# Seven products inside four of seven gate/up products, one weight ring, and sums of h on GpSimd

### What does this kernel compute?

```python
q, k, v = x @ Wq.T + bq, x @ Wk.T + bk, x @ Wv.T + bv     # width 64
S = sigmoid(decay) * S + v_t k_t^T                         # scan over the tokens
o_t = S @ q_t
x = layernorm(x + (x + o @ Wo.T + bo))
gate, up = x @ (w_gate / 127).T, x @ (w_up / 127).T        # int weights, hidden 3072
h = silu(gate) * up
x = layernorm(x + h @ (w_down / 127).T)
```

### Which lines change?

From the third chunk (chunk 2) on, products 2, 3, 4 and 5 of each gate/up block ("leaf" products) are split once more into seven, each inner product with 8 matmuls of 128 columns instead of a share in 32 matmuls with 256. Products 1, 6 and 7 ("z") stay as they were and are put between the steps of the leaf products. Every inner product goes to one of PSUM banks 2 to 5; it is copied (4 in a block, ScalarE) or added (24 in a block, VectorE) to SBUF before the next inner product uses that bank. The inner sums of the weights are made in chunk 1 by VectorE and GpSimd, written to a new DRAM scratch, and loaded at 3584 columns a leaf product, against 2048 before. The inner sums of x1 are made in the down round. One ring of 15360 columns holds all weights. GpSimd makes the four sums of h, which VectorE made before, and the down products go in another order, the first one partly between the last leaf steps.

```diff
+CAP = 15360
...
+LEAF = (5, 2, 3, 4)
+ZPR = (1, 6, 7)
+LPR = (1, 2, 6, 5, 7, 3, 4)
+LROLE = (0, 1, 0, 2, 0, 2, 0)
+LQUAD = (0, 0, 1, 3, 3, 1, 2)
+LDEP = {1: 0, 4: 3, 5: 2}
+LFIRST = (0, 2, 3, 6)
+LW = {1: (0, 512), 2: (256, 512), 4: (1024, 256), 5: (1536, 256), 6: (2048, 256), 7: (2560, 256), 3: (3072, 256)}
...
+ZAT = (11, 13, 15, 17, 19, 21, 23, 25, 27, 29, 31, 33, 35, 36, 38, 40, 42, 44, 46, 48, 48)
+NEXT_AT = (2, 3, 4, 5, 6, 7, 8)
+DOWN_AT = (2, 4, 6, 8, 10, 11, 12)
...
+PRD = (1, 5, 2, 6, 7, 4, 3)
...
+    wlf_s = nc.dram_tensor("wlf_s", [NJ, 4, 128, 3584], F16, kind="Internal").ap()
...
+            S = lambda q: STG(k)[:, q * 512:(q + 1) * 512].rearrange("p (d c) -> p d c", c=256)
+            step(e.tensor_tensor(S(0), M(1, 0), M(1, 1), ALU.add))
+            step(e.tensor_tensor(S(2), M(0, 0), M(1, 0), ALU.subtract))
+            settle()
+            step(e.tensor_tensor(S(1), S(0), M(0, 0), ALU.subtract))
+            settle()
+            e.tensor_tensor(S(3), M(0, 1), S(1), ALU.subtract).then_inc(done, 1)
...
+            def z_halves(c, ph, b, h0, h1):
+                nb = b - NB2
+                for h in range(h0, h1):
+                    zi, kd, uu, ku = h // 16, (h // 8) % 2, (h // 4) % 2, h % 4
+                    i = ITEM["z", nb, zi]
+                    if h % 8 == 0:
+                        if kd == 0:
+                            landed(e, i)
+                        if b == blocks(c, 0)[0][0] and kd == 0:
+                            operand_done(e, c, ZPR[zi], 1)
+                        if zi > 0:
+                            e.wait_ge(a_z, 6 * nb + 2 * zi - 2 + kd + 1)
+                        elif b == blocks(c, ph)[0][0]:
+                            bank_after_down(e, (c - 1) * 2 + ph - 1, kd)
+                        else:
+                            e.wait_ge(a_z, 6 * (nb - 1) + 4 + kd + 1)
+                    wo = OFF[i] + kd * 1024 + uu * 512 + ku * 128
+                    xo = CAP + zi * 1024 + ku * 256
+                    for xi in range(2):
+                        x = wreg[:, xo + xi * 3072:xo + xi * 3072 + 256]
+                        ins = e.matmul(PB[kd][:, uu * 256:(uu + 1) * 256], wreg[:, wo:wo + 128],
+                                       x.bitcast(BF16) if xi else x,
+                                       start=(zi == 0 and h % 8 == 0 and xi == 0),
+                                       stop=(h % 8 == 7 and xi == 1), skip_group_check=zi > 0)
+                    if h % 8 == 7:
+                        ins.then_inc(p_z, 1)
...
+            def lf_step(c, ph, b, l, s):
+                nb = b - NB2
+                W, p, q = 4 * nb + l, LEAF[l], LPR[s]
+                i = ITEM["lf", nb, l]
+                if s == 0:
+                    landed(e, i)
+                    if b == blocks(c, 0)[0][0]:
+                        operand_done(e, c, p, "c")
+                used = last_leaf(LBANK(W, s), 4 * (blocks(c, ph)[0][0] - NB2), W, s)
+                if used is None:
+                    bank_after_down(e, (c - 1) * 2 + ph - 1, LBANK(W, s))
+                else:
+                    lf_evacuated(e, *used)
+                bank = PB[LBANK(W, s)]
+                for kd in range(2):
+                    for k2 in range(2):
+                        wo = OFF[i] + LW[q][0] + kd * LW[q][1] + k2 * 128
+                        xo = LX[p] + (q - 1) * 256 + k2 * 128
+                        for xi, xsrc in ((0, x1H), (1, x1L)):
+                            opens = s in (0, 1, 3)
+                            ins = e.matmul(bank[:, kd * 128:(kd + 1) * 128], wreg[:, wo:wo + 128],
+                                           xsrc[:, xo:xo + 128],
+                                           start=(opens and kd == 0 and k2 == 0 and xi == 0),
+                                           stop=(kd == 1 and k2 == 1 and xi == 1), skip_group_check=not opens)
+                ins.then_inc(p_lf, 1)
...
+            def slot2(c, ph, bs, j, k):
+                b = bs[j][0]
+                for t in (2 * k, 2 * k + 1):
+                    l, s = t // 7, t % 7
+                    if l < 3:
+                        z_halves(c, ph, b, ZAT[t - 1] if t else 8, ZAT[t])
+                    elif j < 2:
+                        z_halves(c, ph, bs[j + 1][0], NEXT_AT[s - 1] if s else 0, NEXT_AT[s])
+                    else:
+                        dn2_part(c, ph, 0, DOWN_AT[s - 1] if s else 0, DOWN_AT[s])
+                    lf_step(c, ph, b, l, s)
...
+            def lf_add(b, l, s):
+                nb = b - NB2
+                e.wait_ge(p_lf, 28 * nb + 7 * l + s + 1)
+                if l == 0:
+                    e.wait_ge(a_lf, 4 * nb + {1: 1, 4: 3, 5: 2}[s])
+                elif s == 0:
+                    if l == 2:
+                        e.wait_ge(v_x, 2 * nb + 1)
+                    else:
+                        e.wait_ge(a_z, 6 * nb + {1: 2, 3: 6}[l])
+                        if l == 3:
+                            e.wait_ge(v_x, 2 * nb + 2)
+                elif s in LDEP:
+                    e.wait_ge(v_lf, 24 * nb + 3 + 7 * (l - 1) + LDEP[s] + 1)
+                d = quad(LDST(b, l), s)
+                e.tensor_tensor(d, LOUT(4 * nb + l, s), d, ALU.add).then_inc(v_lf, 1)
...
+            def x5_first(b):
+                nb = b - NB2
+                e.wait_ge(a_z, 6 * nb + 4)
+                e.wait_ge(a_lf, 4 * nb + 4)
+                e.wait_ge(v_lf, 24 * nb + 3)
+                e.tensor_tensor(R1P(b), R1P(b), X5P, ALU.add).then_inc(v_x, 1)
...
+                e.tensor_tensor(RP, SP_, X5P, ALU.add).then_inc(v_x, 1)
...
+            def h2(b, q):
+                e.wait_ge(a_sg, b * 4 + q + 1)
+                g = (E1G(b, 512), R1G(b, 512), WS(R2G, 512), WS(S21G, 512))[q]
+                t = (E1U(b, 512), R1U(b, 512), WS(R2U, 512), WS(H21, 512))[q]
+                e.scalar_tensor_tensor(t, t, float(QSC * HSC), g, ALU.mult, ALU.mult).then_inc(v_h, 1)
...
+                    x5_first(b)
+                for t in (2 * k, 2 * k + 1):
+                    l, s = t // 7, t % 7
+                    if t == 21:
+                        x5_second(c, b)
+                    if l > 0 or s not in LFIRST:
+                        lf_add(b, l, s)
+                if k == 1 and j > 0:
+                    h2(b - 1, 3)
+                if k == 8:
+                    h2(b, 0)
+                if k == 12:
+                    h2(b, 1)
+                if k == 13:
+                    h2(b, 2)
...
+            def hs(c, b, q):
+                nb = b - NB2
+                if q == 0:
+                    e.wait_ge(v_h, b * 4 + 3)
+                    if b == blocks(c, 0)[0][0]:
+                        e.wait_ge(v_in, 4 * (c - 2) + 4)
+                    e.tensor_tensor(WS(HS1, 512), R1U(b, 512), WS(R2U, 512), ALU.add).then_inc(g_s, 1)
+                elif q == 1:
+                    e.wait_ge(g_s, nb * 4 + 1)
+                    e.tensor_tensor(WS(HS2, 512), WS(HS1, 512), E1U(b, 512), ALU.subtract).then_inc(g_s, 1)
+                elif q == 2:
+                    e.wait_ge(g_s, nb * 4 + 2)
+                    e.tensor_tensor(R1U(b, 512), E1U(b, 512), R1U(b, 512), ALU.subtract).then_inc(g_s, 1)
+                else:
+                    e.wait_ge(v_h, b * 4 + 4)
+                    e.wait_ge(g_s, nb * 4 + 3)
+                    lo_done(e, b, 1)
+                    e.tensor_tensor(E1U(b, 512), WS(H21, 512), WS(HS2, 512), ALU.subtract).then_inc(g_s, 1)
...
+            def tail2(c, b, J, k):
+                if k == 0:
+                    lo2(b, J, 5)
+                if k == 1:
+                    hs(c, b, 1)
+                    hs(c, b, 2)
+                if k == 2:
+                    lo2(b, J, 6)
+                if k == 3:
+                    lo2(b, J, 7)
+                    lo2(b, J, 2)
+                if k == 4:
+                    hs(c, b, 3)
+                if k == 5:
+                    lo2(b, J, 3)
```

More of the change, by code:

```diff
@@ new lines, with ring_table @@
+PRD = (1, 5, 2, 6, 7, 4, 3)
+SETM = {1: 0, 3: 1, 5: 2, 6: 3}
+XC2 = ((3, "a"), (1, 0), (2, "a"), (1, 1), (3, "b"), (2, "b"), (2, "c"), (5, "a"), (6, 0), (5, "b"),
+       (5, "c"), (6, 1), (7, 0), (7, 1), (4, "a"), (4, "b"), (3, "c"), (4, "c"))
+XC2_AT = {2: (0, 1), 3: (1, 3), 5: (3, 5), 6: (5, 6), 7: (6, 8), 8: (8, 10), 9: (10, 12), 10: (12, 14),
+          11: (14, 15), 12: (15, 17), 13: (17, 18)}
+XS2 = ((0, 0), (0, 1), (0, 2), (1, 0), (1, 1), (1, 2), (0, 3), (1, 3))
+def ring_table(NCH):
+    items = []
+    for c in range(1, NCH):
+        for ph in range(2):
+            for j in range(3):
+                if c == 1:
+                    items += [("gu", 3 * ph + j, m) for m in range(7)]
+                else:
+                    nb = (c - 2) * 6 + ph * 3 + j
+                    items += [("z", nb, 0), ("lf", nb, 0), ("z", nb, 1), ("lf", nb, 1), ("z", nb, 2),
+                              ("lf", nb, 2), ("lf", nb, 3)]
+            items += [("dn", (c - 1) * 2 + ph, m) for m in range(7)]
```

(132 more changed lines are left out.)

428 lines of the change are left out of this document (392 added, 36 removed).

### Where does the old version spend its time?

One profiled execution on the slowest core, in us unless ns is written; L12 is line 12 of the kernel. 1 busy time (PEld: TensorE's weight loads), 2 busy tenths in 40 slices (PEclk: granted clock), 3 DMA queues, 4 the chain that ended last, 5 costly groups with the idle time before them and its releaser, 6 DMA issues.

```text
span 1977.0 us, 41905 instructions; the slowest of 8 cores (1970.9 to 1977.0 us)
## 1 busy us (share of the span) xinstructions
PE 1930.4 (98%) x14923; PEld 1446.2 (73%) x14923; DVE 1065.5 (54%) x1782; ACT 634.4 (32%) x1206; POOL 707.7 (36%) x688
## 2 busy tenths in 40 slices
PE   7899899999999999999999999999999999999998
PEld 4785666958779586886859768596786958778684
DVE  6777886545454464543545445554445545455244
ACT  4441333313433133331333213332233313333132
POOL 4441344512444034440354303543134512344031
PEclk9999999999999999999999999999999999999999
DMA  8699985734448344473536635375353744547433
GB/s 201 161 234 215 212 218 184 254 134 170 135 131 276 111 171 144 147 254 109 180 113 205 213 121 173 116 233 189 113 176 124 228 167 126 167 125 218 126 126 123
DMA packets 114193, 337.36 MB, mean 171 GB/s; under 512 B 10211, under 2 KB 42468, under 8 KB 113990
## 3 DMA queue, kind: packets, MB, share of 16 engines
q1 hardware_dynamic: 92038, 269.52, 42.4%
q0 software_dynamic: 13888, 50.47, 10.8%
q10 hardware_dynamic: 8064, 14.68, 2.5%
HBM read 303.70 MB, written 49.81 MB: 179 GB/s over the span
## 4 chain that ended last, share of the span: by engine, by line
PE 90%; DVE 3%; DMA 3%; issue 2%; ACT 1%; POOL 1%; SPq 0%; DVEq 0%; ACTq 0%; POOLq 0%
PE pb L471 56%; PE pb L517 28%; PE pb L419 1%; PE pb L329 1%; PE pb L330 1%; PE pb L331 1%; DMA wreg<-wdn_s 1%; DMA wreg<-wguT 1%; DMA xt<-x 1%; PE pb L403 1%; PE pb L402 1%; DMA ws<-xT 0%; DVE xt L1097 0%; PE pb L347 0%; DVE ws L1058 0%
## 5 line engine op out<-in xcount | busy, mean ns | idle before, releaser
L471 PE MATMUL pb<-x1H,wreg 128*128 128x256 f16 x5376 | 1183.3, 273 | 17.1 <-ACT ws L707 7.9
L471 PE MATMUL pb<-x1L,wreg 128*128 128x256 bf16 x5376 | 1183.3, 273 | 0.0
L1360 POOL TENSOR_TENSOR hL<-ws,hH 128x512 bf16<-128x512 f32 (+1 forms) x375 | 423.7, 1148 | 935.5 <-ACT hH L723 935.5
L471 PEld LDWEIGHTS pb<-x1H,wreg 128*128 128x128 f16 x5376 | 526.5, 98 | 89.0 <-issue 22.8
L471 PEld LDWEIGHTS pb<-x1L,wreg 128*128 128x128 f16 x5376 | 526.5, 98 | 64.9
L517 PE MATMUL pb<-wreg,hH 128*128 128x512 f16 x1344 | 510.5, 380 | 7.2 <-DVE xt L1097 5.3
L517 PE MATMUL pb<-wreg,hL 128*128 128x512 f16 x1344 | 510.4, 380 | 0.0
L1097 DVE SCALAR_TENSOR_TENSOR xt<-pb,xt 128x512 f32<-128x512 f32 x252 | 172.5, 690 | 288.0 <-PE pb L517 287.1
L723 ACT CAST hH<-ws 128x512 f16<-128x512 f32 (+1 forms) x375 | 203.0, 575 | 269.2 <-DVE ws L1069 182.9
L517 PEld LDWEIGHTS pb<-wreg,hH 128*128 128x128 f16 x1344 | 131.6, 98 | 167.6 <-issue 17.5
L517 PEld LDWEIGHTS pb<-wreg,hL 128*128 128x128 bf16 x1344 | 131.7, 98 | 150.8 <-issue 1.1
(11 more groups left out here) (183 smaller groups left out, 1439.5 us busy)
## 6 DMA issues: line engine op xcount, KB each, us to landing
wreg<-wgu_s SPq DMA_DIRECT2D x294, 512.0 KB, 3.9
wreg<-wdn_s SPq DMA_DIRECT2D x98, 768.0 KB, 4.3
xt<-x POOLq DMA_DIRECT2D x32, 512.0 KB, 9.1
wgu_s<-wreg SPq DMA_DIRECT2D x24, 640.0 KB, 8.5
xs<-xT ACTq DMA_DIRECT2D x56, 256.0 KB, 5.2
out<-xt POOLq DMA_DIRECT2D x28, 512.0 KB, 6.6
wreg<-wguT POOLq DMA_DIRECT2D x24, 512.0 KB, 11.8
wdn_s<-wreg SPq DMA_DIRECT2D x12, 640.0 KB, 6.1
```

The costliest lines, as they stand in the source:

```text
L471: ins = e.matmul(bank[:, uu * 256:(uu + 1) * 256], wreg[:, wb[uu] + ku * 128:wb[uu] + ku * 128 + 128], xsrc[:, off:off + 256], start=(OPEN ...
L1360: e.tensor_tensor(HT(hL, p, J, u), HSRC(b, p, width(u)), HT(hH, p, J, u), ALU.subtract).then_inc(g_lo, 1)
```

### What were the times without the change?

| what | value |
| --- | --- |
| time, median of 3 | 1980.43 us (1978.86 to 2122.41) |
| the profiled execution, its own time | 1978.57 us |
| its span, slowest core | 1977.0 us |
| TensorE matmul busy | 1930.4 us (98%), 14923 matmuls |
| TensorE weight load busy | 1446.2 us (73%) |
| VectorE busy | 1065.5 us (54%) |
| ScalarE busy | 634.4 us (32%) |
| GpSimd busy | 707.7 us (36%) |
| DMA | 337.36 MB, mean 171 GB/s |
| chain that ended last | TensorE 90%; gate/up matmuls 56%, down matmuls 28% |

### What happened to the run time?

Change in run time: +13.7%.

The changed kernel takes 2250.76 us (median of 4 runs, 2244.43 to 2254.6), the kernel before 1979.64 us (median of 4, three of them from 1977.44 to 1980.43 and one of 2122.41): a ratio of 1.1371 (95% interval 1.133 to 1.1411), 271 us slower.

What follows compares the result with a forecast made beforehand. The prediction took TensorE to bound the kernel: 1980 us, less 59 for fewer columns, plus 65 for waits (29 a block's, 24 a chunk's, 12 at phase ends), gave 1986 us, range 1925 to 2080.

Steps and rivals of the forecast that it cites:

- TensorE bounds the kernel: In the 83 us gate/up stretch TensorE is busy throughout, VectorE 42.33 us; only TensorE's columns and new waits move the end.
- Fewer columns save 59 us: Per chunk, 768 matmuls of 256 columns (84 us) become 1344 of 128 (74 us at 55 ns): 59 us over six chunks.
- The fear that weight loads would hold these matmuls at 82 ns: Strongest way to slower: 1344 matmuls take 110 us a chunk, time about 2140 us even without waits.
- Waits inside the blocks: TensorE waits for VectorE's queue before reusing a bank: about 0.8 us a block (29 us) and 4 us a chunk (24 us).
- its own rule: Between inner products of one bank, TensorE's 1.3 us less a 0.4 us addition leaves VectorE about 0.5 us before TensorE waits.
- VectorE's durations: In VectorE's queue: additions about 0.4 us, four multiplications a block of some 0.69 us, layer-norm steps of 1622 ns.
- GpSimd's longer series at phase ends: Before the down products GpSimd makes sums and low parts in series: about 1 us for each of twelve phases, 12 us.
- DMA holds: DMA grows from 3.7 to 5.2 MB a block, at a share of 0.68 in the busiest stretch, and was expected to hold.

### Why was the prediction wrong?

I forecast 1986 us (1925 to 2080), about no change; the kernel took 2250.76 us against 1979.64 us. By its steps:

- **TensorE bounds the kernel.** True before (98% busy, 4 us of waits in chunks 2 to 7), false after: it is 87% busy and only 53% of the chain that ended last.
- **Fewer columns save 59 us.** Right, as far as the trace can say: no run shows the saving alone. Matmuls of 128 columns follow each other every 55 ns in the trace. The Trainium skill, "TensorE: Matmul & The Clock Gate", section "Back-to-back issue gap", gives N/2.4 + 2.5 ns for a single gap, 56 ns at 128 columns, and the trace agrees with that even in an unbroken stream; its figure for a stream with a weight load each, 81 ns, does not hold here, and the measurement decides. The fear that weight loads would hold these matmuls at 82 ns, which would have given 2140 us, was wrong: the time is worse than that, from another cause.
- **Waits inside the blocks: 53 us forecast, 160 us measured. This is the step that failed most.** I counted the direct steps of one queue: how long an operation of VectorE delays the next addition that empties a bank, at the durations of the kernel before. The 53 us were 29 us for two additions over 1024 elements and four multiplications of h in each block, and 24 us for layer norm. Even this sum was too low by its own rule, that an operation may last 0.5 us before TensorE waits: at 0.69 us for 512 elements the two additions take some 1.38 us each, so they alone would have been about 1.8 us a block, 63 us, and not 29. In the trace TensorE waited 75 us right behind these two additions, 38 us behind layer-norm operations, and 32 us for copies of ScalarE, which I had put at nothing.

  The cause of the slowdown is that TensorE now stands and waits for other engines, 285 us beyond an unbroken stream in chunks 2 to 7 where it was 4 us. An inner product must be taken out of its bank within about 1.3 us, by a queue that is in order and itself waits for ScalarE, which waits for GpSimd. In the place that costs most, an inner product behind VectorE's first addition of product 5 (58 us in 36 blocks), all four engines were in the chain for 21 us, and for 32 us VectorE was late with its own queue, behind layer norm. With VectorE's additions behind the inner products cut to 16 elements, the kernel took 2153.84 us; with GpSimd's work on h cut to 16 columns 2124.43 us; with both, and the weight sums left out, 2038.29 us. So no one engine is the cause; it is the coupling of four in-order queues with slack of about 1 us. The kernel with all three left out or cut still stands 59 us above the kernel before, and not all of that is parted into causes: in the blocks it is mostly additions that come late behind layer-norm statistics (19 us), in the down rounds the waits named below.
- **VectorE's durations.** I took 692 ns and up as they were. With two SBUF inputs they depend on what GpSimd does: the addition of product 5 took 1212 to 2475 ns with GpSimd busy and 1210 to 1226 ns with its work on h cut, while additions out of PSUM stayed at 425 ns. The Trainium skill, "SBUF — State Buffer", section "SBUF: two separate sides", states that the two engines share a pair of ports as an exclusive lock, for VectorE operations with two SBUF inputs too. These durations agree with it; the lock itself is in no trace.
- **GpSimd's longer series at phase ends: 12 us forecast, 42 us before down product 5 and 29 us before the transposes of x1 measured.** With its work cut to 16 columns these two fell to 3 and 8 us. I had seen the series, but not its second user, the transposes of x1, whose copies by ScalarE stand behind a cast that waits for GpSimd's last sum of h, nor that it is also the start of the chain into the next block. Giving the sums of h back to VectorE brought 51 us (2199.48 us).
- **Other waits of the down rounds: none forecast.** Product 4 waits 31 us for a bank that VectorE empties late, and product 1 16 us. No run was aimed at these, and they stayed in all (27 to 32 us and 12 to 25 us), so what would remove them is open.
- **Chunk 1: nothing forecast, 47 us measured.** VectorE and GpSimd make the inner sums of the weights there, and the writes of these sums stand in one in-order queue with the loads. With sums and writes left out the kernel took 2208.06 us, and chunk 2 began 40 us earlier.
- **The clock: not considered.** TensorE's granted clock fell beside its longer standstills. Windows of the kernel after, around a wait of 6.00 us for ScalarE:

```profile
1115.00:1119.00 4.00, 2.13 (x10) 0.78 (x8) 0.69 (x1) 1.75 (x3) 3.86 (x5) 1.00 0.30 119
1119.00:1126.00 7.00, 2.87 (x11) 2.16 (x12) 0.00 (x0) 2.37 (x5) 3.46 (x3) 0.53 0.00 0
1126.00:1150.00 24.00, 20.20 (x101) 9.99 (x100) 15.45 (x20) 9.80 (x18) 13.22 (x11) 0.99 0.36 116
```

  The granted clock of 0.53 is almost all at the lower level (1.2 GHz), and in the timeline the first matmuls of 512 columns after that standstill are 0.42 to 0.43 us apart in place of 0.22. In chunks 2 to 7 the clock was at the lower level for 123 us (4 us before the change), and matmuls lost 45 us of the 285 us to it. All of its lower stretches there, but one at the very end, lie beside standstills of 1.7 to 6.2 us. Such a wait is paid for a second time.
- **DMA holds.** Right for this kernel: from chunk 2 on TensorE waited for no load. It is close behind, though: with VectorE's and GpSimd's work cut and the weight sums left out, 20 us of waits for down weights appear.

The account: the span before of 1977, less 59 for columns, plus 285 in chunks 2 to 7, plus 47 in chunk 1, is 2250 us; the span after is 2253.1 us.

### What carries over to other kernels?

When an engine at 98% is given smaller pieces, price not its columns but the time from one piece's end to the next use of its bank: here some 1.3 us had to cover an addition of 0.42 us and whatever stood before it in an in-order queue, and a saving of 3% of the time in columns ended in a loss of 14%. Follow each such wait through all queues, also to engines that never touch the bank, since a busy share of 43% or 61% says nothing about lateness. Work moved to an engine that is idle on average (the sums of h, 51 us), and sums whose writes stand in the queue of urgent loads (43 us), cost time as soon as something behind them is awaited.

### What did the runs show of the hardware that I had not expected?

VectorE's TENSOR_TENSOR of 1024 float32 elements from two SBUF inputs took 1210 to 1226 ns with GpSimd's work on h cut and up to 2475 ns with it, while its additions with one input in PSUM kept 425 ns either way. Stretches at 1.2 GHz came beside standstills of TensorE of some microseconds, in sum 123 us in chunks 2 to 7, which cost 45 us. And 128-column matmuls, each with its own weight load of 98 ns, ran every 55 ns: in the trace the records of the loads overlap with each other as well as with those of the matmuls.
